# Smaller zeroing transfers over more batches, a reordered first pair of batches, and sums loaded buffer by buffer

### Which function is being tuned?

```python
ek = exp(min(k, 30)); ekv = ek * v            # k and v: the side input
a = a * decay + ekv; b = b * decay + ek       # scanned forward and in reverse
num = nf + nb - ekv + euk * v                 # euk = exp(min(u + k, 30))
den = df + db - ek + euk
y = sigmoid(x) * num / max(den, 1e-8) * (0.8 + 0.2 * tf)

h = layernorm(y, ln1); hp = shift(h)          # shift: by one token
xr, xk, xv = (mu * h + (1 - mu) * hp for mu in (mu_r, mu_k, mu_v))
r = sigmoid(xr @ Wr); k = xk @ Wk; v = xv @ Wv
ek = exp(u + k); y = y + (r * ek * v / (ek + 1e-8)) @ Wout
h2 = layernorm(y, ln2); xr2, xk2 = mixes of h2
y = y + sigmoid(xr2 @ cWr) * (relu(xk2 @ cWk) ** 2 @ cWv)
x = x + y

xs = the scan's formula again with x and the second branch's w and u
scores = sigmoid(xs @ gate.T); the 8 best experts of the 2 best of 4 groups
x_lat = xs @ fc1.T                            # 512 to 256 channels
h = relu(x_lat @ w1[e].T) ** 2 * weight[e]; y_lat = sum of h @ w2[e].T
x = x + y_lat @ fc2.T + relu(xs @ up.T) ** 2 @ down.T
```

### What was edited?

The slots are zeroed in 20 transfers instead of 8: four during the second batch's scans, eight in each of the two passes of the loop, from a zero tile of its own; the sums are zeroed in eight halves during the last batch. One numerator buffer becomes single to give room. Ahead of the loop the order of the first loads changes, and the second batch's scans are placed between the steps of the first batch's layer norm; its variance and mean go in between the first batch's products. The last two tiles of the down weights get a place of their own, so that the last w1 loads wait for less. At the end each of the four sums is loaded as soon as its own buffer is complete, the sums are added one after another, and the next batch's transposes stand ahead of a batch's last fc2 product. Declarations of semaphores and a few lines alike are left out.

```diff
@@ -166,13 +166,14 @@
         at_keys = top[0]
         KV = place(2, T)
         EK, EV = (place(T) for _ in range(2))
-        EU, EUV = (place(2, T) for _ in range(2))
+        EU = place(2, T)
+        EUV = place(T)
         F = place(2, 2, T)
         INV = place(T)
         Q2 = place(2, T)
 
-        ZROW = NR[:, 0, 0:ROW]
-        ZEROS = 8
+        ZROW = place(ROW)
+        ZEROS, ZEROED = 20, 2 * RING
 
         RKV = ((0, 1, 2), (3, 4, 7))
         O_BANK = (0, 1, 3, 4)
@@ -198,6 +199,10 @@
 
         def mixed(which):
             return (MIXES[:3], (MR, MK, MV)) if which == 1 else (MIXES[:2:-1], (NK, NR))
+
+        def squares(which, b):
+
+            return MR if which == 1 and not (isinstance(b, int) and b == 1) else NR
 
         def bank(n):
             return psum[:, n, :]
...
@@ -313,6 +317,7 @@
         WS = place(NB)
         EQW = place(2, 2, TOPK)
         FC2 = place(KL, C)
+        DOWNT = place(2, C)
         after = top[0]
         top[0] = end2
         XTB = place(2, 2, KL, P)
@@ -362,7 +367,10 @@
         def part2_sp(sp):
 
             front_done(sp)
-            ld(sp, DOWNW, 'downT').then_inc(S['down_loaded'], 16)
+            sp.wait_ge(S['sums_zeroed'], 16 * ZEROED)
+            down = A['downT'].rearrange("(k p) d -> p k d", p=P)
+            sp.dma_start(DOWNW[:, 0:KS - 2], down[:, 0:KS - 2]).then_inc(S['down_loaded'], 16)
+            sp.dma_start(DOWNT, down[:, KS - 2:]).then_inc(S['down_loaded'], 16)
 
             w1 = A['w1T'].rearrange("e (k p) i -> p e k i", p=P)
             w2 = A['w2T'].rearrange("e (k p) i -> p e k i", p=P)
@@ -381,6 +389,7 @@
             load_w2(0)
             sp.wait_ge(S['up_mm'], KS * 2)
             load_w1(0, quarter)
+            load_w1(E - 2, 2)
             load_w2(1)
             sp.wait_ge(S['up_mm'], KS * 2 + KS // 2)
             load_w2(2)
@@ -390,26 +399,29 @@
             sp.wait_ge(S['up_mm'], KS * B)
             load_w1(quarter + quarter // 2, quarter // 2)
             load_w1(2 * quarter, quarter)
+            for k in range(0, KS - 2, 2):
+                sp.wait_ge(S['down_step'], (KS - 1) * (B - 1) + k + 2)
+                load_w1(E - KS + k, 2)
             sp.wait_ge(S['scattered'], 16 * NT * TOPK)
             for i in range(4):
                 xg_load(sp, i, i, 0)
-            for k in range(0, KS, 2):
-                if k + 2 < KS:
-                    sp.wait_ge(S['down_step'], (KS - 1) * (B - 1) + k + 2)
-                else:
-                    sp.wait_ge(S['down_mm'], K * B)
-                load_w1(E - KS + k, 2)
 
             with sp.Fori(0, NP // 4 - 1) as h:
                 for q in range(4):
                     xg_load(sp, 4 * h + q + 4, q, h)
 
+            def load_sums(b, r):
+                sp.dma_start(YB[:, b, r], sums[r][b * T:(b + 1) * T].rearrange("(n p) d -> p n d", p=P))\
+                  .then_inc(sums_loaded[b][r], 16)
+
             for r in range(RING):
                 sp.wait_ge(y_added[r], 16 * (NB // RING))
-            for b in range(B):
+                if r == 0:
+                    sp.wait_ge(S['m1_mm'], NP)
+                load_sums(0, r)
+            for b in range(1, B):
                 for r in range(RING):
-                    sp.dma_start(YB[:, b, r], sums[r][b * T:(b + 1) * T].rearrange("(n p) d -> p n d", p=P))\
-                      .then_inc(sums_loaded[b], 16)
+                    load_sums(b, r)
             for b in range(B):
                 for m in range(K):
                     sp.wait_ge(S['out_ready'], 4 * b + m + 1)
@@ -444,8 +456,7 @@
 
             pool.wait_ge(S['routed'], 1)
             pool.wait_ge(S['rows_copied'], NT)
-            for q in range(2):
-                pool.wait_ge(S[f'slots_zeroed{q}'], 16 * ZEROS // 2)
+            pool.wait_ge(S['slots_zeroed'], 16 * ZEROS)
             rows_in = slots_in.rearrange("i p d -> (i p) d")
             for n in range(NT):
                 if n % TT == 0:
...
@@ -544,11 +555,11 @@
                 b, k = divmod(n, KS)
                 pe.wait_ge(S['up_ready'], n // 2 + 1)
                 if n == 0:
-                    pe.wait_ge(S['down_loaded'], 16)
+                    pe.wait_ge(S['down_loaded'], 32)
                 for m in range(K):
                     if k == 0 and b:
                         pe.wait_ge(S['down_evac'], K * (b - 1) + m + 1)
-                    ins = pe.matmul(bank(DOWN_BANK[m]), DOWNW[:, k, m * P:(m + 1) * P], HS[:, k],
+                    ins = pe.matmul(bank(DOWN_BANK[m]), (DOWNW[:, k] if k < KS - 2 else DOWNT[:, k - KS + 2])[:, m * P:(m + 1) * P], HS[:, k],
                                     start=(k == 0), stop=(k == KS - 1))
                     if k == KS - 1:
                         ins.then_inc(S['down_mm'], 1)
@@ -642,11 +653,11 @@
                         at(m2, -1, known[q - 1])
 
             pe.wait_ge(S['routed'], 2)
-            pe.wait_ge(S['down_evac'], K * B)
             pe.wait_ge(S['up_relu'], KS * B)
             t1(0, 0, 0)
             t1(1, 1, 0)
-            pe.wait_ge(S['w1_loaded'], 16 * (4 + KS // 2))
+            pe.wait_ge(S['down_evac'], K * B)
+            pe.wait_ge(S['w1_loaded'], 16 * 8)
             pe.wait_ge(S['w2_loaded'], 64)
             m1(0, 0, 0, experts(0))
             four(0, True, False)
@@ -666,19 +677,21 @@
                                            YR[:, b * TT + tt, k * P:(k + 1) * P], IDENT)
                     ins.then_inc(S['yT_mm'], 1)
 
-            def fc2(b):
+            def fc2(b, between):
                 pe.wait_ge(S['yT_ready'], KL * (b + 1))
                 for m in range(K):
                     if b:
                         pe.wait_ge(S['out_ready'], 4 * (b - 1) + m + 1)
                     product(bank((7, 0, 1, 2)[m]), FC2, [YL[:, b % 2, k] for k in range(KL)], m, KL)\
                         .then_inc(S['fc2_mm'], 1)
+                    if m == 2:
+                        between()
 
             pe.wait_ge(S['y_copied'], NP)
             pe.wait_ge(S['fc2_loaded'], 16)
+            latent(0)
             for b in range(B):
-                latent(b)
-                fc2(b)
+                fc2(b, lambda: latent(b + 1) if b + 1 < B else None)
 
         def part2_act(act, step):
             logits(act, range(EARLY, NT))
@@ -906,11 +919,15 @@
 
             def combine(b):
                 whole = YR[:, b * TT:(b + 1) * TT]
-                dve.wait_ge(sums_loaded[b], 16 * RING)
+                for r in range(2):
+                    dve.wait_ge(sums_loaded[b][r], 16)
                 step.did(dve.tensor_tensor(whole, YB[:, b, 0], YB[:, b, 1], ALU.add))
-                step.did(dve.tensor_tensor(YP[:, b % 2], YB[:, b, 2], YB[:, b, 3], ALU.add))
+                dve.wait_ge(sums_loaded[b][2], 16)
                 step.wait()
-                dve.tensor_tensor(whole, whole, YP[:, b % 2], ALU.add).then_inc(S['combined'], 1)
+                step.did(dve.tensor_tensor(whole, whole, YB[:, b, 2], ALU.add))
+                dve.wait_ge(sums_loaded[b][3], 16)
+                step.wait()
+                dve.tensor_tensor(whole, whole, YB[:, b, 3], ALU.add).then_inc(S['combined'], 1)
 
             def out(b):
                 for m in range(K):
@@ -980,15 +997,14 @@
             def zero_slots(z):
 
                 per = SLOT_BLOCKS // ZEROS
-                if z == 0:
-                    sp.wait_ge(S['zero_ready'], 2)
-                sp.dma_start(slots_in[z * per:(z + 1) * per].rearrange("i p d -> p i d"),
+                sp.dma_start(slots_in[bass.ds(z * per, per)].rearrange("i p d -> p i d"),
                              ZROW.rearrange("p (o d) -> p o d", o=1).to_broadcast([P, per, ROW]))\
-                  .then_inc(S[f'slots_zeroed{z % 2}'], 16)
-
-            def zero_sums(r):
-                sp.dma_start(sums[r].rearrange("(i p) d -> p i d", p=P),
-                             ZROW[:, 0:LAT].rearrange("p (o d) -> p o d", o=1).to_broadcast([P, NT + 1, LAT]))\
+                  .then_inc(S['slots_zeroed'], 16)
+
+            def zero_sums(r, half):
+                tiles = (slice(0, NT // 2), slice(NT // 2, NT + 1))[half]
+                sp.dma_start(sums[r].rearrange("(i p) d -> p i d", p=P)[:, tiles],
+                             ZROW[:, 0:LAT].rearrange("p (o d) -> p o d", o=1).to_broadcast([P, tiles.stop - tiles.start, LAT]))\
                   .then_inc(S['sums_zeroed'], 16)
 
             def iteration(b, prev, nxt, items, following):
@@ -999,10 +1015,12 @@
                         load_key(nx)
                     if prev and n == 0:
                         load_x_again(b - 1)
-                    if not prev:
-                        zero_slots(2 * n)
-                        zero_slots(2 * n + 1)
-                        zero_sums(n)
+                    if not prev and n == 0:
+                        sp.wait_ge(S['zero_ready'], 2)
+                    if nxt:
+                        zero_slots(8 * b + n - 4 if prev else n)
+                    else:
```

(129 more changed lines are left out.)

### Where does the old version spend its time?

The page is one execution under the profiler, slowest core; times in us unless marked ns, Lnnn a source line. Parts: engine busy times, 40 slices in busy tenths (PEclk is TensorE's granted clock), DMA queues, the critical chain, the costliest instruction groups (busy, mean ns, idle before and its releaser), DMA issues.

```text
span 1286.4 us, 14175 instructions
## 1 busy us (share of the span) xinstructions
PE 1106.0 (86%) x3686; PEld 649.3 (50%) x3687; DVE 734.9 (57%) x1387; ACT 460.8 (36%) x694; POOL 595.3 (46%) x461
## 2 busy tenths in 40 slices
PE   0274499997998799889999989988999999999928
PEld 0131144433443344354544434437888888888813
DVE  8565458889998999870585000013444444444325
ACT  3352347444744474352221111102333343333401
POOL 3212304551455145620007666643777777777710
PEclk9977799998998899999999999998999999999959
DMA  3859921000301020301205645275777777777684
GB/s 132 295 181 359 359 75 50 18 24 4 119 16 24 1 90 17 133 1 53 79 9 176 231 161 197 102 244 115 130 126 128 128 122 132 122 129 128 80 249 164
DMA packets 125746, 157.57 MB, mean 122 GB/s; under 512 B 8720, under 2 KB 103952, under 8 KB 125712
## 3 DMA queue, kind: packets, MB, share of 16 engines
q1 hardware_dynamic: 96528, 117.83, 29.9%
q0 software_dynamic: 29184, 39.34, 16.4%
HBM read 79.67 MB, written 77.46 MB: 122 GB/s over the span
## 4 chain that ended last, share of the span: by engine, by line
PE 53%; DVE 19%; issue 8%; another core or an unknown queue 6%; DMA 5%; SPq 4%; ACT 2%; POOL 1%; DVEq 0%; POOLq 0%; ACTq 0%
PE banks L599 11%; PE banks L620 11%; PE banks L1595 8%; PE banks L528 8%; DMA arena<-fT 4%; PE banks L551 4%; DVE arena L1375 4%; DVE arena L1472 3%; PE banks L610 3%; PE banks L589 3%; PE banks L1613 2%; PE banks L511 2%; DVE arena L1356 2%; DVE arena L1383 1%
## 5 line engine op out<-in xcount | busy, mean ns | idle before, releaser
L1595 PE MATMUL banks<-arena 128*128 128x512 f32 x896 | 390.8, 597 | 28.3 <-ACT arena L1130 18.5
L473 POOL DMA_INDIRECT sums<-arena x160 | 249.6, 1560 | 121.4 <-ACT arena L726 90.6
L1595 PEld LDWEIGHTS banks<-arena 128*128 128x128 f32 x896 | 171.4, 192 | 245.6 <-issue 225.5
L461 POOL DMA_INDIRECT slots_in<-arena x128 | 129.2, 1009 | 102.5 <-issue 88.6
L599 PE MATMUL banks<-arena 128*128 x640 | 153.3, 383 | 8.7 <-issue 8.7
L528 PE MATMUL banks<-arena 128*128 128x512 f32 x320 | 146.8, 607 | 6.1 <-ACT arena L697 3.2
L620 PE MATMUL banks<-arena 128*128 x640 | 151.2, 379 | 0.0
L1613 PE MATMUL banks<-arena 128*128 128x512 f32 (+1 forms) x64 | 46.2, 888 | 96.4 <-DVE arena L1438 72.3
L881 DVE SCALAR_TENSOR_TENSOR arena<-arena 128x256 f32<-128x256 f32 x160 | 72.1, 490 | 98.1 <-ACT arena L711 98.1
L599 PEld LDWEIGHTS banks<-arena 128*128 128x128 f32 x640 | 116.5, 192 | 21.7 <-issue 8.9
L620 PEld LDWEIGHTS banks<-arena 128*128 128x128 f32 x640 | 115.4, 190 | 12.4
(11 more groups left out here) (179 smaller groups left out, 1366.0 us busy)
## 6 DMA issues: line engine op xcount, KB each, us to landing
slots_in<-arena SPq DMA_DIRECT2D x8, 2800.0 KB, 18.3
arena<-slots_in SPq DMA_DIRECT2D x80, 280.0 KB, 3.2
sums<-arena SPq DMA_DIRECT2D x4, 2176.0 KB, 20.4
arena<-fT SPq DMA_DIRECT2D x32, 256.0 KB, 2.7
arena<-xT SPq DMA_DIRECT2D x8, 1024.0 KB, 5.6
arena<-w2T SPq DMA_DIRECT2D x4, 2048.0 KB
arena<-sums SPq DMA_DIRECT2D x16, 512.0 KB, 8.4
arena<-w1T SPq DMA_DIRECT2D x2, 2048.0 KB
```

The source lines that it names most:

```text
L461: pool.indirect_dma_start(rows_in, bass.IndirectOffsetOnAxis(ap=POSU[:, n, j:j + 1], axis=0), XLR[:, n], None).then_inc(S['scattered'], 16)
L473: pool.indirect_dma_start(sums[g % RING], bass.IndirectOffsetOnAxis(ap=DESTU[:, g:g + 1], axis=0), YO[:, i % 4, c], None, compute_op=ALU.add)\
L1595: ins = pe.matmul(out, w[:, k, m * P:(m + 1) * P], x[:, k], start=(k == 0), stop=(k == kt - 1))
```

### What were the times without the change?

| What | Value |
|---|---|
| Time, median of 3 | 1288.86 us |
| Profiled execution: time, span | 1288.49 us, 1286.4 us |
| Busy share PE, DVE, ACT, POOL | 86%, 57%, 36%, 46% |
| Mean granted clock of TensorE | 0.95 |
| Zeroing of the slots | 8 transfers of 2800.0 KB, 18.3 us to landing each |
| Zeroing of the sums | 4 transfers of 2176.0 KB, 20.4 us to landing each |
| Fastest slices of the page's DMA row | 359 GB/s |

### What did the forecast say?

Ahead of the loop, one DMA queue and an order of work were taken to bound the kernel. Savings of 38 us there, 8 before the experts, and 5, 2 and 4 at the end sum to 57: 1233 us, likely 1220 to 1250.

### Did it help?

The edit saved 3.8% of the run time.

The changed kernel takes 1239.88 us (median of four runs, 1237.62 to 1244.45) against 1289.97 us beside it: a ratio of 0.9615, with a 95% interval of 0.9583 to 0.9646. It is faster by some 50 us. The profiled execution has a span of 1235.9 us, where that of before has 1286.4 us.

A forecast was written before the change was run, and what follows sets the result against it.

The forecast's parts named there:

- the part ahead of the loop: Up to the loop's first product: spread zeroing and new order bring it near 148 us, 38 us less.
- VectorE's work to the second batch's y stage: Ahead of the loop, from 51 us: four 9 us slots, about 14 us of VectorE, waits; y stage near 110 us.
- 9 us of waits: Ahead of the second y stage: some 9 us of waits for the mean and the last scaling.
- The strongest way to the other side: In the loop: each of 24 zeroing pieces delays its next key by 3.2 us; 77 us back, about 1309 us.
- A piece of the slots: Spread zeroing: 1.12 MB lasts some 3 us in a slot of about 9 us, so keys no longer wait.
- loading the last w1 weights earlier: Before the experts: the last w1 load, 8.19 us, loaded earlier leaves only the first gather; 8 us less.
- loading sums early: At the end: three of four sums, landing in 8.07 us, move ahead of the last scatter; 5 us less.
- additions: At the end: two additions less on the path, 2 us.
- transposes: At the end: transposes between the products save about 1.2 us three times, 4 us.

### Why the forecast of 1233 us was near, and where its terms missed

**The main cause is the zeroing, 21 to 23 of the 50 us.** In the kernel before, 31 MB of zeroing went through the sync engine's queue during the second batch's scans, and key loads stood behind it: one landed in 12.70 us, 6.84 of them its issue, where an undisturbed one takes 2.68 us. VectorE waited 22 us for two such keys, as its timeline of the kernel before shows:

```profile
120.52 0.43 DVE L1356 TENSOR_SCALAR arena<-arena 128x512 f32<-128x512 f32 x1 [13.46 <-DMA arena<-fT]
...
143.33 0.43 DVE L1356 TENSOR_SCALAR arena<-arena 128x512 f32<-128x512 f32 x1 [8.57 <-DMA arena<-fT]
```

With the zeroing alone cut smaller and spread over later batches, 0.44 us of these waits were left and the kernel before became some 21 us faster (1266.51 us, ratio 0.984, 0.9813 to 0.9868); with the zeroing alone put back the changed kernel lost about 21 us of its 50 (1260.31 us). Read at the first product of the loop over the middle batches, the two runs and the two kernels make a square ("order" is the order of the first loads, norm steps and scans ahead of the loop):

| Loop's first product, us | Old order | New order |
|---|---|---|
| Zeroing in the second batch's scans | 186.16 | 176.24 |
| Zeroing spread | 163.59 | 153.07 |

The spread zeroing is worth 22.6 us in the old order and 23.2 in the new, the order 9.9 and 10.5 us: two causes that hardly depend on each other, together 33.1 us. No run separates the smaller size of the transfers from their later place.

The Trainium skill's page "DMA: Bandwidth & Descriptors" (Queues, rings and completion order) says that on each DMA engine the descriptors of a queue row are consumed in ring order. The trace agrees: a key issued behind the zeroing landed in 12.70 us, one issued ahead of a small zeroing in about 2.9.

**The forecast said that the part ahead of the loop would give 38 us; it gave 33.1.** That is the term that failed most. The forecast added up VectorE's work to the second batch's y stage (the step that ends its scans), put that near 110 us, with 9 us of waits, and the loop's first product 38 us behind it. The stage came at 113.31 us, after 12.16 us of VectorE's waits, and the product at 153.07.

But the path that was forecast is not the one that bound: in the changed kernel the chain of waits does not pass the second y stage. It passes TensorE, whose products for the first batch run from 82.87 to 116.44 us without a gap; the second batch's mean follows them at once, 3.1 us after the y stage began. TensorE is busy for 68.4 of the 71 us from 82 to 153 us, so by this trace the 5.40 us that VectorE waited for GpSimd just ahead of the y stage cost nothing, and a y stage at 110 us would have left the mean where it was. The 33.57 us of products had no term in the sum. At the pace of the loop's own products (64 in 27.48 us) these 72 would take 30.9, 2.7 us less: after 10.8 us of idling TensorE's granted clock was 0.50 of full speed (1.2 GHz) in their first 4 us and 1.00 from 89 us on. A wait of 3.49 us ahead of the products is on the path too and had no term: a key issued behind the last four weight matrices, 4 MB, landed in 5.97 us. How the 5 us divide between the products and this wait, no run shows. From the start of that mean to the loop's first product pass 36.6 us, close to what was forecast.

**What the new order gains is mostly given back.** With the zeroing spread in both, the new order brings the y stage forward from 134.66 to 113.31 us, 21.4 us, since VectorE's waits from 46 us on shrink from 32.5 us (3.82 + 4.04 + 8.81 + 5.06 + 0.44 + 5.04 + 3.82 + 1.44) to 12.2. But the path from there to the loop grows from 28.9 us to 39.8: TensorE still has the first batch's products to end, and then the whole output projection (14.00 us, of which 6.87 lay on the path in the old order) and the mean of the first batch's second norm (3.43 us) stand ahead of the loop, behind the second batch's norm. So 10.5 us remain. The forecast had this projection and this mean in its sum.

**The zeroing in the loop cost nothing, as the sum took it.** The strongest way to the other side was that each of 24 pieces would delay the next key by 3.2 us, 77 us in all. From the loop's first product to the shared expert's first product pass 446.9 us in the changed kernel and 446.0 with the zeroing alone spread; without pieces in the loop it is 446.6 before and 447.0 with the zeroing put back. The median key lands in 2.9 us instead of 2.7. A piece of the slots was reckoned to last some 3 us and took 5.8 in the median from issue to landing, still less than the 9 us or so between two key loads. The keys of the loop thus did not stand behind the pieces to any extent that the trace shows.

**Ahead of the experts 8 us were forecast for loading the last w1 weights earlier, and 8.0 measured.** From the end of the scatter into the slots, where the first gather is issued, to the experts' first product pass 13.1 us before (859.77 to 872.86) and 5.05 after. With the loads for the last eight experts alone put back behind the first gathers, 13.9 us pass again and the span is 10.4 us longer (one run). Some 1.2 us more came because the scatter ended earlier relative to the shared expert's first product, 225.9 us behind it instead of 227.0; over the six kernels this distance lies anywhere from 225.8 to 227.6 us, so nothing ties it to the change.

**At the end 11 us were forecast (5 for loading sums early, 2 for additions, 4 for transposes) and 8.5 measured.** The early loads are the term that was mis-sized. From the last scatter to the first transpose pass 17.15 us before and 12.61 after, 4.5 us less; with the first batch's four sums alone loaded together again 14.40. So the early loads give 1.8 us, and by difference the additions one after another 2.7. The sum had no term for what the three early loads do to the transfer they run beside: the last scatter's landing grew from 3.69 to 5.88 us, and the last load still took 5.32. From the first transpose to the last output addition pass 38.46 us before and 34.52 after, 3.9 us less. Of these, 3.0 fit the forecast's reason: some 1.0 us less for each of the last three batches (from one batch's transposes to the next pass 7.74 us instead of 8.74). The other 0.9 lie in the first batch's products: 16 of them took 9.56 us before, 12 took 6.91 after. These vary without a change to them (8.01 us for 12 in the run with only the w1 loads put back), so that the 4 us came out is in part luck.

The same page of the Trainium skill (Issuing engines are not separate DMA queues) says that transfers started by different engines run on the same 16 DMA engines and interleave. The trace agrees: GpSimd's scatter is 2.2 us longer beside the sync engine's loads.

The sum that was measured, 33.1 - 0.3 + 9.2 + 8.5 = 50.5 us, stands against the 57 that were forecast (57 off 1288.86 is 1232; 1233 was stated). 1239.88 us lies inside the stated range of 1220 to 1250; 5 us of the difference are the part ahead of the loop and 2.5 the end, less 1.2 that the stretch before the experts gave more.

### What carries over to other kernels?

A bulk transfer that nobody waits for still delays the small loads behind it in its queue: here it helped to cut it to pieces that end within the time between two small loads and to spread them over later stages, in which the DMA engines had moved 45 GB/s before. Which of the two matters more, no run shows. When work is brought forward, follow it to the next point that everything waits for: here a stage of VectorE came 21 us earlier and the loop 10.5, since TensorE's products had become the last to end. Loading early beside the transfer that ends last can be worth less than the load's duration: here three early loads made that transfer 2.2 us longer.

### What did the runs show of the hardware?

An issue of the sync engine takes longer while its queue still holds the zeroing. The sync engine's timeline of the kernel before (L958 loads a key, L985 zeroes slots, L990 zeroes sums, L965 loads x):

```profile
90.40 0.35 SPq L958 DMA_DIRECT2D arena<-fT  x1
90.80 5.44 SPq L985 DMA_DIRECT2D slots_in<-arena  x2
96.28 7.85 SPq L990 DMA_DIRECT2D sums<-arena  x1
104.24 7.17 SPq L965 DMA_DIRECT2D arena<-xT  x1
...
130.60 6.84 SPq L958 DMA_DIRECT2D arena<-fT  x1
```

The same key load was issued in 0.35 us onto an idle queue and in 6.84 us behind 7.8 MB of zeroing, so the zeroing also delayed whatever that engine had next in its program. In the changed kernel no key load's issue took more than 0.37 us.
